# Casts one a unit, jobs out of the down units, weights ahead of x, and slot 1 in the other PSUM buffer

**Trace summary.** The page is one execution under the profiler, slowest core; times in us unless marked ns, Lnnn a source line. Parts: engine busy times, 40 slices in busy tenths (PEclk is TensorE's granted clock), DMA queues, the critical chain, the costliest instruction groups (busy, mean ns, idle before and its releaser), DMA issues.

```text
span 3343.9 us, 45345 instructions; the slowest of 8 cores (3334.1 to 3343.9 us)
## 1 busy us (share of the span) xinstructions
PE 3174.7 (95%) x14452; PEld 1413.2 (42%) x14452; DVE 2468.4 (74%) x3324; ACT 1019.4 (30%) x1100; POOL 331.9 (10%) x527
## 2 busy tenths in 40 slices
PE   5999999999999999999779999999999999999996
PEld 2444444444444444444334444444444444444442
DVE  4798877546899995578657886777788877767775
ACT  2766664115666651122001110112311111101123
POOL 3000000001011000001001102101100000120010
PEclk8999999999999999999989999999999999999998
DMA  9787866679899856688989997635733642362253
GB/s 150 127 146 133 131 92 137 115 154 169 144 160 187 145 150 120 149 208 122 142 194 219 178 180 257 160 104 174 232 126 135 213 163 88 139 239 89 89 196 126
DMA packets 152960, 517.01 MB, mean 155 GB/s; under 512 B 13582, under 2 KB 54798, under 8 KB 119708
## 3 DMA queue, kind: packets, MB, share of 16 engines
q0 software_dynamic: 65184, 315.65, 50.3%
q1 hardware_dynamic: 87548, 198.47, 17.9%
HBM read 573.79 MB, written 142.65 MB: 214 GB/s over the span
## 4 chain that ended last, share of the span: by engine, by line
PE 64%; DVE 19%; DMA 7%; issue 5%; ACT 2%; another core or an unknown queue 1%; DVEq 1%; POOL 1%; ACTq 0%; SPq 0%; POOLq 0%
PE pp L946 40%; PE pp L876 11%; PE pp L763 10%; DVE cbuf L1309 4%; DVE drv L1340 3%; DMA lxs<-jq 2%; DMA wr<-w8s 2%; DVE drv L1345 1%; DVE drv L1336 1%; DMA parts<-pbuf 1%; DMA row<-sts 1%; ACT sqb L1231 0%; DVE sb L1709 0%; ACT sqb L1228 0%
## 5 line engine op out<-in xcount | busy, mean ns | idle before, releaser
L763 PE MATMUL pp<-ln,slab 128*128 128x512 bf16 x4032 | 888.4, 381 | 13.6 <-DVE seam L1316 6.3
L763 PEld LDWEIGHTS pp<-ln,slab 128*128 128x128 bf16 x4032 | 394.9, 98 | 496.7 <-issue 27.8
L946 PE MATMUL pp<-XA,W 128*128 128x512 bf16 x1536 | 368.1, 383 | 24.1 <-DVE tb L1662 24.1
L946 PE MATMUL pp<-XA,wr 128*128 128x512 bf16 x1536 | 365.8, 381 | 2.8 <-ACT gq L1239 2.8
L1206 ACT ACTIVATE tb<-pp 128x512 f32<-128x512 f32 x144 | 85.5, 594 | 852.5 <-PE pp L946 849.0
L1309 DVE SCALAR_TENSOR_TENSOR cbuf<-pp,chanv_s,cbuf 128x1021 f32<-128x1021 f32 (+2 forms) x192 | 245.8, 1280 | 81.5 <-ACT cbuf L1132 68.1
L946 PEld LDWEIGHTS pp<-XA,W 128*128 128x128 bf16 x1536 | 147.5, 98 | 218.7 <-issue 52.0
L946 PEld LDWEIGHTS pp<-XA,wr 128*128 128x128 bf16 x1536 | 151.0, 98 | 188.2 <-issue 10.2
L946 PE MATMUL pp<-XB,W 128*128 128x512 bf16 x768 | 187.5, 388 | 32.6 <-DVE tb L1662 32.1
L401 POOL DMA_DIRECT2D wr<-w8s x144 | 77.9, 541 | 1382.0 <-PE pp L946 1306.2
L946 PE MATMUL pp<-XB,wr 128*128 128x512 bf16 x768 | 182.5, 379 | 10.1 <-DVE XB L1733 10.1
(11 more groups left out here) (203 smaller groups left out, 4156.2 us busy)
## 6 DMA issues: line engine op xcount, KB each, us to landing
wr<-w8s POOLq DMA_DIRECT2D x144, 1024.0 KB, 5.7
w8s<-wf POOLq DMA_DIRECT2D x72, 512.0 KB, 12.9
slab<-win POOLq DMA_DIRECT2D x64, 512.0 KB, 9.1
slab<-wgt POOLq DMA_DIRECT2D x64, 512.0 KB, 11.7
slab<-wout POOLq DMA_DIRECT2D x32, 1024.0 KB, 11.7
parts<-pbuf SPq DMA_DIRECT2D x32, 1024.0 KB, 8.2
rbuf<-parts SPq DMA_DIRECT2D x64, 512.0 KB, 5.6
cxs<-stage SPq DMA_DIRECT2D x16, 896.0 KB, 11.9
```

What stands on the lines that cost most here:

```text
L763: last = t.matmul(pp[pj][:, s * HW:(s + 1) * HW], slab[:, col + k * 128:col + (k + 1) * 128], bk(ln1, 2 * k + s), start=(k == 0), stop=(k ...
L946: last = t.matmul(bnk, wt[:, col + k * 128:col + (k + 1) * 128], block(p, k), start=(start and k == 0), stop=(stop and k == 7), skip_group ...
```

**Timings so far.**

| | before |
|---|---|
| median of 3 runs, us | 3345.78 (3345.49 to 3346.54) |
| profiled execution: its own time, us | 3345.45 |
| profiled execution: span of the slowest core, us | 3343.9 |
| spans of the eight cores, us | 3334.1 to 3343.9 |
| mean granted TensorE clock of a core, share of full speed | 0.980 to 0.982 |
| TensorE matmul (PE) busy | 3174.7 us, 95% |
| VectorE (DVE) busy | 2468.4 us, 74% |
| ScalarE (ACT) busy | 1019.4 us, 30% |
| GpSimd (POOL) busy | 331.9 us, 10% |

**Reference program.**

```python
def attn(hidden_states, in_proj_w, gate_proj_w, out_proj_w, conv_w, conv_b, dt_w, dt_b, A_log, Bp, Cp, Dp):
    proj = hidden_states @ in_proj_w.T
    gate = sigmoid(hidden_states @ gate_proj_w.T)
    conv = conv_b + sum(pad(proj)[:, k:k + L, :] * conv_w[:, k] for k in range(4))
    X = silu(conv).reshape(B, L, NHEADS, 64)
    dt = softplus(einsum('blhp,hp->blh', X, dt_w) + dt_b)
    decay = exp(dt[..., None] * -exp(A_log))
    drive = dt[..., None] * Bp * X
    # states: s = decay * s + drive along the 2048 tokens
    y = Cp * states + Dp * X
    return (y.reshape(B, L, INNER) * gate) @ out_proj_w.T

def ffn(x, gate_w, up_w, down_w, gate_scale, up_scale, down_scale):
    qmm = lambda x, w, scale: (x @ float8_e4m3(w)) * scale
    return qmm(silu(qmm(x, gate_w, gate_scale)) * qmm(x, up_w, up_scale), down_w, down_scale)

x = x + layernorm(attn(layernorm(x), ...))
x = x + layernorm(ffn(layernorm(x), ...))
```

**Patch.** Seven edits: slot 1's projection goes to `pp[1]`; the sums of the second quarter stand between slot 0's products over its first 512 tokens instead of behind them; slot 0's tanh stands ahead of its silu; the norm of the later quarters is spread over more slots, one piece each; the casts of the feed-forward weights are given out by `CAST_UNIT`, at most one a unit, from unit 0 to 59, instead of up to three a unit from 0 to 55; the jobs of the second half move from units 12 to 38 to 12 to 61, with none in the down units; and in a unit (and a slot) the weights are queued ahead of x, and the cast last. The waits of the moved work follow it.

```diff
--- before.py
+++ after.py
@@ -41,7 +41,7 @@
 
 
 def proj_pp(n):
-    return 0 if n < STAT_END else n % 2
+    return n % 2 if n == 1 or n >= STAT_END else 0
 
 
 def conv_before(n):
@@ -57,7 +57,7 @@
 CAST_SLOT = {n: i for i, n in enumerate(list(range(7, 31, 2)) + list(range(NC + 3, NC + 27, 3)))}
 PRE = len(CAST_SLOT)
 JOB_SLOT = {NC + 6 + (3 * d) // 2: d for d in range(16)}
-JOB_UNIT = {n: d for d, n in enumerate([12, 14, 16, 17, 18, 20, 21, 22, 24, 26, 28, 30, 32, 34, 36, 38])}
+JOB_UNIT = {n: d for d, n in enumerate([12, 14, 25, 27, 29, 31, 33, 35, 49, 51, 53, 55, 57, 58, 60, 61])}
 
 UNITS = []
 for _h in range(2):
@@ -84,6 +84,15 @@
 
 
 PAIRED = [n for n in range(NU - 1) if UNITS[n][0] == "PF"]
+
+
+CAST_UNIT = {n: PRE + i for i, n in enumerate(list(range(16)) + list(range(16, 24, 2)) + list(range(24, 40))
+                                              + list(range(40, 48, 2)) + list(range(48, 60)))}
+
+
+def cast_sem(i):
+    return 0 if i < PRE else 1 + (i - PRE) // 8 % 3
+
 
 FOUT = {}
 _d = 0
@@ -435,11 +444,11 @@
                             slab_load(NC + m)
                     if n in CAST_SLOT:
                         cast8(CAST_SLOT[n], 0)
-                    if n + 2 in JOB_SLOT:
-                        job_x(JOB_SLOT[n + 2])
                     if cc + 5 < NC:
                         g.wait_ge(t_gate, n + 1)
                         slab_load(n + 5)
+                    if n + 2 in JOB_SLOT:
+                        job_x(JOB_SLOT[n + 2])
                     first = ({27: (0, 0), 28: (0, 1), 30: (1, 0), 31: (1, 1)},
                              {28: (0, 0), 29: (0, 1), 30: (1, 0), 31: (1, 1)})[h]
                     if cc in first:
@@ -484,29 +493,19 @@
                     g.wait_ge(q_r0, 16 * (b + 1))
                     g.tensor_add(o22[:, :], tb[:, :], bk(rbuf, 3)).then_inc(p_tr, 1)
                     g.tensor_add(o11[:, :], tb[:, :], bk(rbuf, 0)).then_inc(p_tr, 1)
-                if n + 2 in JOB_UNIT:
-                    job_x(16 + JOB_UNIT[n + 2])
                 if n + 3 < NU:
-                    for at_unit, j, cnt in ((20, 1, 20), (40, 2, 8), (48, 3, 16), (64, 3, 24)):
-                        if n + 3 == at_unit:
-                            g.wait_ge(q_c8[j], 16 * cnt)
+                    if n + 3 < 72 and n + 3 >= PRE and (n + 3 - PRE) % 8 == 0:
+                        turn = (n + 3 - PRE) // 24
+                        g.wait_ge(q_c8[cast_sem(n + 3)], 16 * (8 * turn + min(8, 72 - n - 3)))
                     g.wait_ge(tp, 7 * n + 6)
                     g.wait_ge(v_w7, 2 * NDU + n + 1)
                     g.wait_ge(v_w1, 2 * NDU + n + 1)
                     g.wait_ge(v_w43, 2 * NDU + n + 1)
                     unit_weights(n + 3)
-                if n < 16:
-                    cast8(PRE + n, 1)
-                if n % 4 == 1 and n < 16:
-                    cast8(PRE + 16 + n // 4, 1)
-                if 8 <= n < 16 and n % 2 == 0:
-                    cast8(40 + (n - 8) // 2, 2)
-                if 16 <= n < 24 and n % 2 == 1:
-                    cast8(44 + (n - 16) // 2, 2)
-                if 24 <= n < 40:
-                    cast8(24 + n, 3)
-                if 48 <= n < 56:
-                    cast8(16 + n, 3)
+                if n + 2 in JOB_UNIT:
+                    job_x(16 + JOB_UNIT[n + 2])
+                if n in CAST_UNIT:
+                    cast8(CAST_UNIT[n], cast_sem(CAST_UNIT[n]))
 
 
         def sy(y):
@@ -590,17 +589,12 @@
                     n = NC * h + s
                     if s % 2 == 0 and s <= 16:
                         store_quad(h, s // 2 - 1)
-                    if h == 0 and s == 6:
-                        store_rows1(2)
-                        for c in range(2):
-                            store_ln1(2, c)
-                    if h == 0 and s == 7:
-                        for c in range(2, 4):
-                            store_ln1(2, c)
-                        store_rows1(3)
-                    if h == 0 and s in (9, 10):
-                        for c in range(2 * s - 18, 2 * s - 16):
-                            store_ln1(3, c)
+                    if h == 0 and s in (6, 7):
+                        store_rows1(s - 4)
+                    if h == 0 and 6 <= s < 10:
+                        store_ln1(2, s - 6)
+                    if h == 0 and 11 <= s < 15:
+                        store_ln1(3, s - 11)
                     if h == 1 and s == 5:
                         store_mean_row(0)
                     if h == 1 and s == 3:
@@ -699,9 +693,10 @@
                     qn = UNITS[n + 1][3]
                     y.wait_ge(q_ps, 16 * BEF["P0 P1"][n + 1 - 24 + 1])
                     y.wait_ge(p_tr, 2 * BEF["P1 PF"][n + 1])
-                    if n == 39:
-                        y.wait_ge(v_lx, 48)
-                        y.wait_ge(q_lx, 256)
+                    if n in (39, 63):
+                        quads = 8 + sum(1 for m in JOB_UNIT if m < n) // 2
+                        y.wait_ge(v_lx, 3 * quads)
+                        y.wait_ge(q_lx, 16 * quads)
                     y.dma_start(bks(rbuf, 0, 3, 0, 4), part_h[qn, :, 0:4:3, :]).then_inc(q_r0, 16)
                 if n == 11:
                     job_a(16)
@@ -739,6 +734,8 @@
                 Q, j = g8 // 8, g8 % 8
                 if j == 0 and Q > 0:
                     t.wait_ge(v_m1, 4 * Q - 1)
+                if g8 == 16:
+                    t.wait_ge(v_cv, conv_before(2))
                 x_landed(t, g8)
                 for e in range(2):
                     t.matmul(bank(2), ones_bf[:, :], x_tiles(Q, 2 * j + e, 1)[:, 0, :],
@@ -764,7 +761,7 @@
                                         bk(ln1, 2 * k + s), start=(k == 0), stop=(k == ND - 1))
                 return last
 
-            def first_slot(s):
+            def first_slot(s, between):
 
                 for k in range(ND):
                     t.wait_ge(v_ln1, 4 * s + k // 4 + 1)
@@ -776,6 +773,8 @@
                                  bk(ln1, 2 * k + s), start=(k == 0), stop=(k == ND - 1))
                     if s == 1 and k == ND - 1:
                         b.then_inc(t_gate, 1)
+                    for g8 in between.get(k, ()):
+                        stats(g8)
 
             def dt_proj(m):
 
@@ -818,18 +817,18 @@
                     older = [m for m in range(NC * h, n) if proj_pp(m) == pj]
                     if older:
                         t.wait_ge(v_cv, conv_before(older[-1] + 1))
-                    elif h == 0 and pj == 1:
-                        t.wait_ge(v_m1, 15)
+                    elif n == 1:
+                        t.wait_ge(v_m1, 7)
                     elif h == 1:
                         t.wait_ge(v_d, (6 * 7 + 4, 6 * 7 + 6)[pj])
                         t.wait_ge(s_dc, 16)
+                    if n == STAT_END + 1:
+                        t.wait_ge(v_m1, 15)
                     t.wait_ge(q_in[j], 16 * SLAB_TURN[n])
                     if n == 0:
                         t.wait_ge(q_gt[j], 16)
-                        first_slot(0)
-                        for g8 in range(8, 16):
-                            stats(g8)
-                        first_slot(1)
+                        first_slot(0, {7: (8, 9), 11: (10, 11), 15: (12, 13, 14, 15)})
+                        first_slot(1, {})
                         continue
                     stat = STAT_SLOT
                     if n in stat:
@@ -1094,6 +1093,13 @@
                     s.wait_ge(v_scan, m)
                 s.activation(dkb[:, :], dtb[:, :], AF.Exp, scale=negA[:, cc:cc + 1]).then_inc(s_dk, 1)
 
+            def gate_tanh(n):
+
+                s.wait_ge(t_gate, n + 1)
+                if n >= 2:
+                    s.wait_ge(v_comb, n - 1)
+                s.activation(tl(gth, n % 2), pp[2][:, :], AF.Tanh, scale=0.5).then_inc(s_gth, 1)
+
             def rows_raw(h):
 
                 s.wait_ge(t_as, 8 * (h + 1))
@@ -1133,22 +1139,25 @@
                                  scale=cv(9, cc)).then_inc(s_tap, 1)
                     if cc >= 1:
                         decay(n - 1)
-                    if n in (5, 8):
-                        math1(n // 4 + 1)
+                    if n == 5:
+                        math1(2)
+                    if n == 10:
+                        s.wait_ge(v_u1, 12)
+                        math1(3)
                     if n == NC + 2:
                         rows_first(0)
                     if n == NC + 5:
                         rows_second(0)
                     load_act_set(s, nc, SILU)
+                    if n == 0:
+                        gate_tanh(n)
                     s.wait_ge(v_cv, conv_before(n) + (3 if h == 0 else 4))
                     if n >= 2:
                         s.wait_ge(v_y, n - 1)
                         s.wait_ge(t_dt, n - 1)
                     s.activation(tl(Xb, n % 2), tl(cbuf, n % 2), AF.Silu).then_inc(s_X, 1)
-                    s.wait_ge(t_gate, n + 1)
-                    if n >= 2:
```

(14 more changed lines are left out.)

**Predicted.** The prediction took TensorE to bound the kernel except where it is made to wait. Its terms, 9.3 + 48 + 3 - 3 = 57 us saved, gave 3288 us, range 3274 to 3306.

**Effect.** Run time stayed within half a per cent, down by 0.41%.

The changed kernel takes 3334.13 us (median of 9 runs; eight of them lie between 3331.09 and 3340.39). The ratio to the kernel before is 0.9959, with a 95% interval of 0.9947 to 0.997: 0.4% faster, about 12 us, where 57 us were forecast. In some executions of any of these kernels the cores of one die, or of both, show a lower granted clock and take some per cent longer, and the times compared here are those of the other executions, or of the die that kept its clock.

The account below looks back on a forecast made before the run.

Parts of the forecast that it names:

- 9.3 us at slot 1: Slot 1's input projection: using the other PSUM buffer removes a 6.3 us TensorE wait and 3.0 us of slow matmuls.
- 48 us of the stalls of the feed-forward units 8 to 23: Feed-forward units 8 to 23, 1600 to 1800 us: 58 us lost to waits and lower clock, 48 us expected back.
- 3 us before them: Before 1600 us: 508 matmuls took 120 us where 111 would do; perhaps 3 of those 9 us come back.
- Both terms: At slot 1: TensorE's 6.3 us wait for slot 0's taps, and 3.0 us extra for the 32 matmuls behind it.
- the woven sums: Slot 0: weaving eight sums between its products moves work of an engine busy anyway; counted as 0.
- both causes: Units 8 to 23: VectorE waits 29.9 us for quad stores, jobs being too close, and 19.9 us for weights behind casts.
- the 3 us for what moves behind unit 23: Units 40 to 61: moved casts and jobs join stretches running like 1820 to 1900 us; 3 us charged for new waits.
- a job every second unit: Pace of 1820 to 1900 us, 367 matmuls in 80 us with one cast a unit, taken as the reference rate.
- the last jobs standing close again: Among the jobs moved to units 40 to 61: the reason given for charging 3 us of new waits.

**Why the prediction was wrong.**

**What was said.** Up to 1800 us the change takes back some 60 us: 9.3 us at slot 1, 48 us of the stalls of the feed-forward units 8 to 23, 3 us before them. The casts and jobs that move to units 40 to 61 cost 3 us; those that move to units 25 to 35 were given no cost. Forecast: 3288 us. Measured: 3334.1 us.

**Slot 1 was right.** The forecast said that TensorE would no longer wait for slot 0's taps, nor run slowly behind that wait. From slot 0's first matmul to the one behind slot 1's first 32, core 5 took 81.39 - 31.78 = 49.6 us before and 68.88 - 29.42 = 39.5 us after, 10 us less; over the eight cores it is 7.1 to 10.1 us. The forecast was 9.3. Both terms are seen: TensorE's wait of 6.3 us for slot 0's taps and, behind it, matmuls at a lower granted clock (before, on core 5: 0.93 from 60 to 68 us, 0.50 from 68 to 76 us, the lower of the two levels, 1.2 of 2.4 GHz, and full from 80 us on). The Trainium skill's page "TensorE: Matmul & The Clock Gate", section "What's actually happening", says that an idle array stands at the half clock and a busy one at the full clock. The trace agrees, with 0.50 behind the wait of 6.3 us. With slot 1's projection put back into the buffer of slot 0 and nothing else, the wait was back at 6.29 us, and feed-forward unit 0 came 11.5 us later, counted from slot 0's first matmul (one execution, mean over the cores). That the woven sums bring nothing was also right: in that run, which keeps them, slot 0's second half of tokens begins 23.0 to 24.1 us behind its first, against 23.7 to 24.4 us before. From slot 1 to feed-forward unit 0 the two kernels differ by 1 us on average (1359.1 and 1358.0 us), so the norm spread over more slots and the earlier tanh show nothing; no run leaves these two out alone.

**The stalls up to 1800 us went, as forecast and a little more.** 1422 matmuls ran from 1480 to 1800 us on the slowest core where 1160 ran before: 262 at 0.218 us (the pace of 1820 to 1900 us before) are 57 us against the forecast 51. By units, 8 to 23 took 250.1 us on average over the cores before and 194.4 us after. With the jobs put back to their old units they took 215.2 us: 35 of the 56 us come from the casts and the queue order, 21 us from the jobs. The forecast named both causes but didn't divide them, and no run divides the casts from the queue order.

**The step that failed is the 3 us for what moves behind unit 23.** Between the slowest cores of the two kernels it was 60 us (2265 matmuls before, 1990 after, from 1800 to 2300 us), on core 5 37 us, and by units 24 to 63 it was 52 us on average over the cores (495.4 us before, 547.1 after). This is the main cause of the measured outcome. It has two main parts, each shown by its own run, and a remainder.

*Jobs in up units: 27 us.* The forecast took the pace of the stretch 1820 to 1900 us before the change, "a job every second unit", for the new places. But there the jobs stood in the even units, the gate units, and the change puts 12 of the 16 into the odd ones, the up units, where VectorE has nine operations more to do. With 11 of these moved back by one unit each, and nothing else, the kernel took 3307.2 us instead of 3334.1, and units 24 to 39 took 198.0 us instead of 216.9 (198.2 before). The casts there are not the cause: with the jobs at their old places and these casts kept, units 24 to 39 took 198.8 us and units 48 to 63 took 196.2 us (196.7 before, 215.8 after). How it comes about can be read from VectorE's timeline of the changed kernel, in a round with a job in an up unit (start, length, operation; core 2), with TensorE's wait at its end:

```profile
1826.78 0.69 DVE L1577 TENSOR_TENSOR W__143<-wr 128x1024 bf16<-128x1024 bf16 x1 [0.44 <-PE pp L945]
1827.39 0.68 DVE L1457 TENSOR_TENSOR ja<-ja,rr 128x1024 bf16<-128x1024 bf16 x1
...
1832.38 0.68 DVE L1703 TENSOR_TENSOR sb<-pp,sb 128x512 f32<-128x512 f32 x1
1832.98 0.74 DVE L1717 SCALAR_TENSOR_TENSOR fm<-pp,usc_s,gq 128x512 bf16<-128x512 f32 x1
...
1839.14 0.41 DVE L1748 TENSOR_TENSOR XB<-fm,XB 128x512 bf16<-128x512 bf16 x1
...
1841.21 0.68 DVE L1673 TENSOR_TENSOR tb<-tb,pp 128x512 f32<-128x512 f32 x1
...
1843.27 0.68 DVE L1577 TENSOR_TENSOR W__143<-wr 128x1024 bf16<-128x1024 bf16 x1
```

```profile
1842.04 3.20 PE L945 MATMUL pp<-XA,W 128*128 128x512 bf16 x8 [3.28 <-DVE tb L1673]
```

The job (with its quad) takes VectorE from 1827.39 to 1832.38 us, 5.0 us. The up unit's own work follows without a pause, and the same point of the next unit comes at 1843.27 us, 16.5 us behind 1826.78, where this round began, while TensorE needs 12 us for a unit. So the next unit's subtraction into `tb`, which its fifth product waits for, is late and TensorE waits 3.28 us; behind a job without the quad (3.2 us) it waits 1.42 us. In a gate unit of the kernel before, the same job of 5.0 us fits, as the round there lasts 12.2 us with it (core 5):

```profile
1831.00 0.68 DVE L1566 TENSOR_TENSOR W__143<-wr 128x1024 bf16<-128x1024 bf16 x1
...
1843.24 0.68 DVE L1566 TENSOR_TENSOR W__143<-wr 128x1024 bf16<-128x1024 bf16 x1
```

Over the stretch of the changed kernel from 1800 to 1945 us VectorE is busy 79% of the time and looks as if it had room: it has it in every second unit.

*Casts among the down units P1: 15 us.* In the kernel before no cast was given to a unit of P1 (the eight down units 40 to 47); the change puts one into every second of them. A P1 unit also stores and loads partial sums, and the addition into the one `pbuf` waits until the store of the unit before has landed. The median store landed in 7.7 us on core 5 before and in 12.4 us (up to 18.6) on core 2 after, where VectorE waited 40 us for it, and TensorE 24 us for VectorE. P1 took 98.9 to 103.7 us over the cores before and 105.6 to 129.8 us after. With these four casts moved to the slots, and nothing else, it took 96.7 to 97.6 us, the kernel took 3319.5 us, and on its slowest core VectorE waited 4.9 us for the stores, whose median was 8.1 us. The casts go out on GpSimd's queue and the stores on SP's; the Trainium skill's page "DMA: Bandwidth & Descriptors", section "Issuing engines are not separate DMA queues", says that both run on the same 16 DMA engines and interleave. The landing times, 12.4 us with the casts and 8.1 us without them, agree with it.

*The last jobs: some 9 us.* With both moves together the kernel took 3284.6 us in one run, 49 us below the changed kernel, and 3308.7 us in another, in which two cores had a clock of 0.980 and the other six, at 0.987 to 0.990, ended by 3290.4 us. Units 24 to 39 took 198.3 us and P1 96.7 us on cores 4 to 7, no more than before, but units 48 to 63 took 205.3 us against 196.7. The prediction's 3 us were meant for new waits, with "the last jobs standing close again". It is read from the trace, and no run moves these jobs alone: the job of unit 60 waits 4.6 us for the store of the quad before it, the job of unit 61 stays in an up unit, and TensorE waits 2.5 us behind each of them.

So the gain that the prediction counted was there; it was given back later.

**The slowest core is not the typical one.** In the changed kernel the P1 units differ from core to core, 105.6 to 129.8 us where it was 98.9 to 103.7 us before, and the core with the longest P1, core 2, set the time of the profiled execution. It is no property of this core: in the seven other executions between 3331 and 3340 us the slowest was core 0, 3, 6 or 7. Why a core loses more than another in P1 is open; no run tells it.

**What to carry to other kernels.**

When work is moved to another unit, price it in the unit it lands in, phase by phase: here the units alternate in kind, VectorE has room for a job in one kind and not in the other, and the mean busy share of the stretch hides it. Ask too what the new neighbours in the DMA queues wait for: a transfer that nobody waits for can still delay a store whose single buffer holds up the next unit. And a pace taken from a stretch holds for another place only if the mix there (which unit the job stands in, which transfers run beside it) is the same.

**What the runs showed that was not expected.**

Short stalls of TensorE can cost more than their length. On core 2 of the changed kernel eight matmuls took 3.57 us behind a wait of 6.37 us in P1, and 1.89 us behind one of 1.42 us:

```profile
1869.10 1.89 PE L945 MATMUL pp<-XA,W 128*128 128x512 bf16 x8 [1.42 <-DVE tb L1673]
...
1979.23 3.57 PE L945 MATMUL pp<-XB,W 128*128 128x512 bf16 x8 [6.37 <-DVE tb L1673]
```

From 1800 to 2300 us TensorE was idle for 51 us on core 2 of the changed kernel and for 9 us on core 5 of the kernel before, 42 us more, but the 275 matmuls that failed to run are worth 60 us. The mean granted clock of the P1 stretch was 0.91 on core 2 of the changed kernel and 1.00 on core 5 of the kernel before. Not every wait is followed by slow matmuls: behind the one of 1.42 us the eight took 1.89 us, as they do without a wait.
